# Fewer stores ahead of the first scan, and late second forms of eight tiles, in a selective-scan layer on eight cores

## The edit

Only blocks 0 to 2 still store the bf16 u weights; for the other 13 the cast DMA that `narrow_z` issues takes the u half and the z half of a block together, twice the columns, later. The 2 MB copy of `xh0` into `lnx` moves from ahead of the first scan to the second turn of the scan loop (z of blocks 1 and 2 then reads `xh0` itself). Three cast DMAs (two of `narrow_dt`, one of `narrow_z`) move from ahead of the scans into them. The second forms of tiles 0 to 7 are no longer made with the first ones, but one at a time with the blocks 8 to 15. The first half of u for blocks 0 and 1 is put between the first tiles, the diagonal matrices of blocks 0 and 1 are built with the first tiles, those of D behind the others, and the first product is made one scan at a time.

```diff
@@ -129,6 +129,21 @@
     return range(min(NT, TT + 12 * i // 7), min(NT, TT + 12 * (i + 1) // 7))
 
 
+def late(i):
+
+    return range(i - NK, i - NK + 1) if NK <= i < NJ else range(0)
+
+
+def xn_order():
+    for i in range(NJ + 1):
+        yield from late(i - 1)
+        yield from made(i - 2)[1:2]
+        yield from made(i - 1)[0:1]
+
+
+XN = {n: k for k, n in enumerate(xn_order())}
+
+
 def part(q, p):
...
         xhz = lnx.rearrange("p (a k t) -> p a k t", a=TT, k=NK)
         fbx = dl.rearrange("p a t -> p (a t)")
+        lnl = fbx.bitcast(BF16).rearrange("p (n d) -> p n d", n=4)
         fbr = [wu[0:3, 0, :], wu[0:3, 1, :]]
...
             if kind == "T":
-                return p_t[p], e_t[p], n
+                if p:
+                    return p_t[1], e_t[1], TT // 2 + XN[n]
+                if n < TT:
+                    return p_t[n % 2], e_t[n % 2], n // 2
+                return p_t[0], e_t[0], n - TT // 2
...
         def place(p, kind, n):
 
+            if kind == "T" and n < TT and p == 0:
+                return bank[2 + n % 2]
...
             def store_ln(n):
                 read_out(h, 1, "T", n)
-                h.dma_start(out=xn_sp[:, n, :], in_=zr[:, n % 3, :]).then_inc(
-                    d_xns[n % 3], 16)
+                if n < TT:
+                    h.dma_start(out=xn_sp[:, n, :],
+                                in_=wu[:, n % 2, :]).then_inc(
+                                    d_xnl[n % 2], 16)
+                    return
+                k = (n - TT) % 3
+                h.dma_start(out=xn_sp[:, n, :], in_=zr[:, k, :]).then_inc(
+                    d_xns[k], 16)
...
                     filled(h, 1, "u", i - 2)
-                h.wait_ge(d_wis[i % 2], 16 * 8)
+                if i < NJ + 3:
+                    h.wait_ge(d_wis[i % 2], 16 * (2 - i % 2))
...
@@ -520,32 +551,30 @@
             for n in range(TT):
                 h.dma_start(out=x0[:, n, :], in_=x_tm[
                     n * 128:(n + 1) * 128, :]).then_inc(d_x0[n], 16)
-                if n == 1:
+                if n == TT - 1:
                     h.dma_start(out=xpf, in_=xpw_t).then_inc(c_ld2, 16)
                     h.dma_start(out=aneg.rearrange("p j s -> p (j s)"),
                                 in_=alog_t).then_inc(c_ld2, 16)
                     h.dma_start(out=msk[:], in_=msk_t).then_inc(c_ld2, 16)
                     h.dma_start(out=fbx[0:3, 0:D], in_=fb_t).then_inc(
                         c_ld2, 16)
-                if n in (4, 7):
-                    load_w(n // 3 - 1)
-            for n in range(TT):
-                store_ln(n)
-                if n < 4:
-                    load_x(TT + n)
+                if n in (3, 5):
+                    load_w((n - 3) // 2)
+            for n in range(4):
+                load_x(TT + n)
                 if n in (0, 2):
                     load_w(2 + n // 2)
-                if n in (5, 7):
-                    store_w((n - 5) // 2)
+            for n in range(2):
+                store_w(n)
             for i in range(NJ):
-                if i == 1:
-                    load_wdt(0)
                 if i + 4 < NJ:
                     load_w(i + 4)
+                for n in late(i - 2):
+                    store_ln(n)
                 for n in made(i - 3)[1:2]:
                     store_ln(n)
-                if 1 <= i < NJ - 1:
-                    store_w(i + 1)
+                if i == 1:
+                    store_w(2)
                 for n in made(i - 2)[0:1]:
                     store_ln(n)
...
-                if i == 1:
-                    load_wdt(1)
+                if i in (2, 8):
+                    load_wdt(i // 8)
...
-            for n in made(NJ - 3)[1:2]:
-                store_ln(n)
+            for i in range(NJ, NJ + 2):
+                for n in late(i - 2):
+                    store_ln(n)
+                for n in made(i - 3)[1:2]:
+                    store_ln(n)
...
-            load_xhz()
             store_b(0)
             for g in range(8):
                 load_b(0, g)
...
+                if q == 1:
+                    load_xhz()
...
             def norm(n, src):
                 h.wait_ge(g_rr, n + 1)
-                for p in range(2):
-                    if n:
+                for p in range(2) if n >= TT else (n % 2,):
+                    if n > TT:
                         filled(h, p, "T", n - 1)
+                    elif n > 1:
+                        filled(h, 0, "T", n - 2 + (p if n == TT else 0))
+                    k = 0 if p and n >= TT else 1
                     i = h.tensor_scalar(
                         ln_tm[:, p, :], src, st[:, n, 0:1],
-                        rr[:, n, 1 - p:2 - p], ALU.subtract, ALU.mult)
+                        rr[:, n, k:k + 1], ALU.subtract, ALU.mult)
                 i.then_inc(v_nm, 1)
+
+            def norm_late(n):
+                if n == 0:
+                    h.wait_ge(v_fb, 1)
+                if n >= 4:
+                    filled(h, 1, "T", n - 4)
+                h.tensor_scalar(
...
             def cast(i):
                 h.wait_ge(d_wi[i % 4], 16 * (i // 4 + 1))
                 if i >= 2:
                     filled(h, 1, "u", i - 2)
-                    h.wait_ge(d_wis[i % 2], 16 * (i // 2))
+                    if i < 5:
+                        h.wait_ge(d_wis[i % 2], 16 * (i // 2))
...
+            def u_half(i, p):
+                filled(h, p, "u", i)
+                h.tensor_copy(
+                    upre[:, i % 2, 3 + p * HT:3 + (p + 1) * HT],
+                    place(p, "u", i)).then_inc(e_u[p], 1)
 
             def u_out(i):
                 if i >= 2:
                     filled(h, 1, "v", i - 2)
-                for p in range(2):
-                    filled(h, p, "u", i)
-                    h.tensor_copy(
-                        upre[:, i % 2, 3 + p * HT:3 + (p + 1) * HT],
-                        place(p, "u", i)).then_inc(e_u[p], 1)
+                    u_half(i, 0)
+                u_half(i, 1)
...
-                if n in (6, 8):
-                    cast(n // 2 - 3)
+                if n in (4, 5):
+                    cast(n - 4)
+                if n in (7, 8):
+                    u_half(n - 7, 0)
...
+                for n in late(i):
+                    norm_late(n)
...
-                    if s % 2 == 0:
+                    if m == 0:
+                        h.wait_ge(g_s, 4)
+                    elif s % 2 == 0 or m == 1:
                         h.wait_ge(g_b, m // 2 + 1)
...
             def tile_xn(n):
                 filled(h, 1, "T", n)
-                if n >= 3:
-                    xn_kept(h, n - 3)
-                h.activation(zr[:, n % 3, :],
-                             place(1, "T", n).bitcast(BF16),
+                if n < TT:
+                    h.wait_ge(d_fbs, 16)
+                    if n >= 2:
+                        h.wait_ge(d_xnl[n % 2], 16 * (n // 2))
+                    dst = wu[:, n % 2, :]
+                else:
+                    if n >= TT + 3:
+                        xn_kept(h, n - 3)
+                    dst = zr[:, (n - TT) % 3, :]
+                h.activation(dst, place(1, "T", n).bitcast(BF16),
                              AF.Copy).then_inc(group(1, "T", n)[1], 1)
...
-                    filled(h, 1, "z", 0)
+                    filled(h, 1, "z", 2)
...
             for n in range(TT):
                 tile_xh(n)
-                tile_xn(n)
-            h.wait_ge(c_ld2, 16 * 4)
-            an = aneg.rearrange("p j s -> p (j s)")
-            h.activation(an, an, AF.Exp).then_inc(a_c, 1)
             for i in range(1, NJ + 1):
+                for n in late(i - 1):
+                    tile_xn(n)
...
             b_out(0)
+            h.wait_ge(c_ld2, 16 * 4)
+            an = aneg.rearrange("p j s -> p (j s)")
+            h.activation(an, an, AF.Exp).then_inc(a_c, 1)
...
+            def turn(n, p, src):
+                fill(p, "T", n)
+                for k in range(NK):
+                    i = h.transpose(
+                        place(p, "T", n).bitcast(BF16)[
+                            :, k * 128:(k + 1) * 128],
+                        src[:, k * 128:(k + 1) * 128], idb[:])
+                i.then_inc(group(p, "T", n)[0], 1)
+
             def tile_t(n):
                 h.wait_ge(v_nm, n + 1)
-                for p in range(2):
-                    fill(p, "T", n)
-                    for k in range(NK):
-                        i = h.transpose(
-                            place(p, "T", n).bitcast(BF16)[
-                                :, k * 128:(k + 1) * 128],
-                            ln_tm[:, p, k * 128:(k + 1) * 128], idb[:])
-                    i.then_inc(group(p, "T", n)[0], 1)
+                if n < TT:
+                    turn(n, 0, ln_tm[:, n % 2, :])
+                else:
+                    for p in range(2):
+                        turn(n, p, ln_tm[:, p, :])
+
+            def tile_late(n):
+                h.wait_ge(v_nl, n + 1)
```

(118 more changed lines are left out.)

## What the kernel has to compute

```python
xn = _layernorm(x)                      # second form here; also the residual of the layer
s  = _L0_attn_ref(xn, ...)              # norms xn again (first form here), then:
    xz = xn2 @ in_proj_w; u, z = split(xz)
    u  = silu(depthwise_conv(u, 4 taps) + conv_b)
    Bm = (u @ x_proj_w)[..., S:]
    delta = softplus(u @ dt_proj_w + dt_proj_b)
    h  = h * exp(delta * A) + (u * delta) * Bm     # for each token; y = h.sum over states
    y  = (y + u * D_param) * silu(z)
    return y @ out_proj_w + xn
g  = silu(tanh(xn @ weight @ aux_weight1 @ aux_weight2 + bias))
return x + s * g
```

## The kernel as it stood

| what | value |
|---|---|
| median of 3 runs | 3011.45 us (3010.27 to 3084.87) |
| profiled execution, its own time | 3010.46 us |
| span of the slowest core | 3008.7 us |
| spans of the 8 cores | 2985.8 to 3008.7 us |
| busy: DVE, POOL, PE, ACT | 2641.0, 2454.5, 2342.6, 2064.0 us |
| DMA moved | 285.55 MB, mean 95 GB/s |
| first scan starts at | 251.34 us |

### Profiler output for the unedited kernel

The page is one execution under the profiler, slowest core; times in us unless marked ns, Lnnn a source line. Parts: engine busy times, 40 slices in busy tenths (PEclk is TensorE's granted clock), DMA queues, the critical chain, the costliest instruction groups (busy, mean ns, idle before and its releaser), DMA issues.

```text
span 3008.7 us, 37589 instructions; the slowest of 8 cores (2985.8 to 3008.7 us)
## 1 busy us (share of the span) xinstructions
PE 2342.6 (78%) x10048; PEld 963.0 (32%) x10048; DVE 2641.0 (88%) x1584; ACT 2064.0 (69%) x2690; POOL 2454.5 (82%) x844
## 2 busy tenths in 40 slices
PE   5976888878776777777868788788768778778789
PEld 3432333333232233222323333333323333333334
DVE  5756999999979999999889999999798998898961
ACT  5756777777767777777667777777666666666641
POOL 5767998898869888888878888888688988888842
PEclk9988999999998888888889999999879999999899
DMA  8885222233233222222132223212252232232234
GB/s 228 220 225 163 65 58 64 70 85 71 57 78 116 71 70 70 64 69 61 60 137 67 70 70 99 70 57 67 84 179 74 92 102 74 91 102 81 77 104 134
DMA packets 158371, 285.55 MB, mean 95 GB/s; under 512 B 76559, under 2 KB 78991, under 8 KB 156824
## 3 DMA queue, kind: packets, MB, share of 16 engines
q1 hardware_dynamic: 154712, 260.08, 27.5%
q0 software_dynamic: 3456, 23.07, 5.2%
HBM read 235.00 MB, written 92.15 MB: 109 GB/s over the span
## 4 chain that ended last, share of the span: by engine, by line
PE 32%; DVE 29%; issue 18%; ACT 13%; POOL 5%; DMA 3%; DVEq 1%; SPq 1%; ACTq 0%; POOLq 0%
DVE hb L855 23%; PE psf L1196 9%; PE psf L1265 7%; ACT psf L1074 6%; PE psf L1310 5%; POOL pbf L1504 4%; PE psf L1251 3%; PE psf L1298 3%; DVE dl L820 2%; PE psf L1215 2%; ACT uc L981 1%; DVE yb L833 1%; ACT L1074 1%; ACT zr L962 1%; DMA lnx<-x_tm 1%
## 5 line engine op out<-in xcount | busy, mean ns | idle before, releaser
L1504 POOL TENSOR_TENSOR pbf<-wu,brep 128x2048 bf16<-128x2048 bf16 x512 | 2076.8, 4065 | 318.1 <-DVE hb L855 298.6
L855 DVE TENSOR_TENSOR_SCAN hb<-psf,hst,pbf 128x1024 bf16<-128x1024 f32 x768 | 1749.9, 2331 | 113.6 <-ACT psf L1074 103.5
L1074 ACT ACTIVATE psf<-dl,aneg 128x1024 f32<-128x1024 f32 x1024 | 1134.4, 1113 | 453.3 <-DVE hb L855 436.7
L1265 PE MATMUL psf<-hb,idb 128*128 128x512 bf16 x2048 | 595.7, 422 | 401.7 <-DVE hb L855 401.0
L855 DVE TENSOR_TENSOR_SCAN hb<-psf,pbf 128x1024 bf16<-128x1024 f32 x256 | 568.6, 2271 | 62.5 <-ACT psf L1074 40.1
L1251 PE MATMUL psf<-uc,wdt 128*128 128x512 bf16 x2032 | 513.1, 416 | 134.3 <-ACT uc L981 128.7
L1265 PEld LDWEIGHTS psf<-hb,idb 128*128 128x128 bf16 x2048 | 188.1, 105 | 765.4 <-issue 657.4
L1196 PE MATMUL psf<-xh,win 128*128 128x512 bf16 x1536 | 392.8, 402 | 11.0 <-ACT uc L981 9.8
L1251 PEld LDWEIGHTS psf<-uc,wdt 128*128 128x128 bf16 x2032 | 211.2, 106 | 431.1 <-issue 240.7
L1215 PE MATMUL psf<-upre,cdg 128*128 128x512 bf16 x1024 | 234.9, 382 | 0.1
L1196 PEld LDWEIGHTS psf<-xh,win 128*128 128x128 bf16 x1536 | 157.4, 103 | 221.5 <-issue 66.9
(11 more groups left out here) (100 smaller groups left out, 1753.2 us busy)
## 6 DMA issues: line engine op xcount, KB each, us to landing
wdt<-wdt_sp SPq DMA_DIRECT2D x64, 512.0 KB, 3.7
win<-win_sp SPq DMA_DIRECT2D x48, 512.0 KB, 3.5
lnx<-x_tm SPq DMA_DIRECT2D x44, 512.0 KB, 4.2
brep<-b_sp SPq DMA_DIRECT2D x32, 512.0 KB, 6.3
out_tm<-lnx SPq DMA_DIRECT2D x32, 512.0 KB, 2.8
yb_sp<-yb SPq DMA_DIRECT2D x63, 256.0 KB, 3.5
cdg<-cd_sp SPq DMA_DIRECT2D x48, 256.0 KB, 3.0
sz_sp<-zr SPq DMA_DIRECT2D x48, 256.0 KB, 2.7
```

The costliest lines, as they stand in the source:

```text
L855: h.tensor_tensor_scan(hb[:, m % 8, :], decays(m), pbf[:, m // 2 % 3, s % 2, :], 0.0 if c == 0 else hst[:, j, s:s + 1], ALU.mult, ALU.add) ...
L1074: h.activation(decays(m), dl[:, q % 2, :], AF.Exp, scale=aneg[:, q % NJ, s:s + 1]).then_inc(a_da, 1)
L1265: x = h.matmul(yps[:, p * HT:(p + 1) * HT], idb[:], hb[:, m % 8, p * HT:(p + 1) * HT], start=(s == 0), stop=False)
L1504: h.tensor_tensor(pbf[:, m // 2 % 3], wu[:, q % 2, None, :].broadcast_to([128, 2, TS]), brep[:, 2 * k:2 * k + 2, :], ALU.mult).then_inc(g_ ...
```

## Timing with the edit

The kernel now needs 0.61% less time.

The changed kernel took 3001.54 us on the median against 3012.23 us before; the ratio is 0.9939 with a 95% interval of 0.9917 to 0.996, which is 12 to 25 us, and the direction and the time lie inside the forecast.

The account below looks back on a forecast made before the run. Ahead of the first scan the DMA queues bound the kernel, TensorE close behind. Head 8, tail 8 and middle 10 us start the first scan 26 us earlier, most reaching the end: 2986 us, with 2970 to 3006 holding it 8 times in 10.

Parts of the forecast that it names:

- shorter head: First tiles: the second form costs ScalarE 1.06 us per tile, so leaving eight out there gives about 8 us.
- the tail: Last block to first scan: Bm store about 2.5 us instead of 10.27, delta last input, scan start about 8 us earlier.
- 9 MB: Traffic taken out ahead of the first scan: 40 us of transfer at 224 GB/s, the most the change can give.
- The middle: Between head and tail, ahead of the first scan: of some 40 us of waits on transfers about 10 go.
- strongest case against itself: In the scans: moved casts, issued by busy GpSimd, each delay a product and loads stall first items; time 3020 us.

## Afterwards

### Why the forecast held, though its terms did not

The forecast put the gain at 26 us of first-scan start in three terms: 8 us from a shorter head (the first eight tiles with one form instead of two), 8 us from the tail between the last block and the first scan, and 10 us of the waits on transfers between, with nothing lost behind the first scan. It gave 2986 us in a range of 2970 to 3006; the median is 3001.54, and the ratio of 0.9939 (0.9917 to 0.996) is 12 to 25 us of 3012.23.

**The cause of the measured gain is the traffic taken out ahead of the first scan.** The three cuts (13 of the u stores, the 2 MB copy, three casts) alone, made in the kernel before, brought the first scan from 240.8 to 215.9 us on the mean of the cores and the time to 0.9907 of before; with the three put back into the changed kernel the first scan was at 240.2 us and the time at 0.9989 (0.9975 to 1.0003). The forecast counted 9 MB; the parts make 6.8 (13 u stores of 0.26 MB, a copy of 2.1, three casts of 1.31 together), and what the profile counts ahead of the first scan fell from 57.25 to 50.36 MB with the cuts alone and to 49.92 with the whole change. At the 228 GB/s of before, 6.9 / 0.228 = 30 us of transfers, an estimate, and 24.9 us of it came through. In queues, up to the first scan, before and then with the whole change:

```profile
DMA packets 21480, 57.25 MB, mean 228 GB/s; under 512 B 2858, under 2 KB 3146, under 8 KB 21249
...
q1 hardware_dynamic: 20865, 53.57, 72.5%
q0 software_dynamic: 592, 3.41, 12.1%
```

```profile
DMA packets 19115, 49.92 MB, mean 220 GB/s; under 512 B 2570, under 2 KB 2858, under 8 KB 19044
...
q1 hardware_dynamic: 18708, 47.56, 70.6%
q0 software_dynamic: 384, 2.10, 9.0%
```

The second queue of each is that of the casts. Before, its 3.41 MB took 12.1% of 251.3 us of 16 engines, 8.9 us for a MB, and the other queue 72.5% for 53.57 MB, 3.4 us for a MB. Bytes are counted as written, in bf16; a cast reads twice as many. By these averages, an estimate, the three casts (1.31 MB) held the engines about as long as the 13 u stores (3.4 MB). Put back alone, the casts delayed the first scan by 6.9 us, the copy by 2.6 and the u stores by 2.1; all three together cost 18.7 us. Two executions differ by some 2 us by themselves: with the copy put back, the convolutions ahead of it ended 2.3 us earlier on the mean of the cores. Counted from the end of these convolutions, the copy costs 4.9 us. So the casts are probably the largest part, the u stores and the copy cannot be ranked by their starts, and neither why a MB of stores delays the first scan so little nor whether the parts make each other worse is shown.

**The middle missed twice, in opposite directions.** The forecast said that the late forms (the second forms of tiles 0 to 7, now made with blocks 8 to 15) come back as work there, but gave that work no price. Mean times over the eight cores (us), with two convolutions as marks; the last two kernels are the one before with the cuts of traffic alone, and the changed one with this traffic put back:

| kernel | start to convolution of block 7 | to that of block 14 | to the first scan | sum |
|---|---|---|---|---|
| before | 127.3 | 85.7 | 27.9 | 240.8 |
| whole change | 115.9 | 83.1 | 22.5 | 221.5 |
| cuts of traffic alone | 126.4 | 64.9 | 24.6 | 215.9 |
| traffic put back | 115.4 | 96.6 | 28.2 | 240.2 |

In the middle column the cuts alone take out 20.8 us, twice the term; with the late forms only 2.7 us of it are left (differences are taken before rounding). The 10 us were a quarter of some 40 us of waits, and these were the lengths of two transfers in the chain that ended last (VectorE's longest wait for such a tile of x there was 8.7 us, for such a store 7.5). They were set that low because TensorE was already busy 16.13 of 20 us there. But that share was taken at a clock of 0.83 and beside waits: with the traffic cut alone, TensorE was busy 76.66 of 80 us from 130 to 210 us at a clock of 1.00, where the kernel before had 60.70 of 80 us at 0.87. Windows of the same core, before and with the traffic cuts alone:

```profile
130.00:210.00 80.00, 60.70 (x365) 30.91 (x364) 44.74 (x93) 44.55 (x102) 44.29 (x58) 0.87 0.95 216
```

```profile
130.00:210.00 80.00, 76.66 (x494) 38.72 (x493) 51.11 (x106) 63.87 (x138) 56.63 (x74) 1.00 0.87 242
```

**The head gave its time and lost more later.** The forecast took 8 us for the eight second forms; by block 7 the new head is 11.3 us ahead of the kernel before, and 11.9 with the traffic put back. No run separates the late forms from the new order there. How the lead is lost is seen on the earlier core of the first pair (core 1 with the whole change, core 0 with the traffic cuts alone): block 7's convolution starts 10.0 us earlier with the whole change than with the traffic cuts alone, and block 14's 5.3 us later. TensorE's timeline with the change (second half of block 0, blocks 7 and 14), and then with the traffic cuts alone (blocks 0, 7 and 14):

```profile
42.18 1.89 PE L1288 MATMUL psf<-upre,cdg 128*128 128x512 bf16 x8
...
111.81 3.63 PE L1288 MATMUL psf<-upre,cdg 128*128 128x512 bf16 x16
...
191.37 3.63 PE L1288 MATMUL psf<-upre,cdg 128*128 128x512 bf16 x16
```

```profile
52.99 3.41 PE L1218 MATMUL psf<-upre,cdg 128*128 128x512 bf16 x15
...
121.81 3.41 PE L1218 MATMUL psf<-upre,cdg 128*128 128x512 bf16 x15
...
186.10 3.41 PE L1218 MATMUL psf<-upre,cdg 128*128 128x512 bf16 x15
```

From block 7 to block 14 that is 79.56 / 7 = 11.4 us for a block instead of 64.29 / 7 = 9.2. What fills the difference is seen in one block of the changed kernel:

```profile
138.93 1.89 PE L1269 MATMUL psf<-uc,win 128*128 128x512 bf16 x8
142.63 0.61 PE L1231 MATMUL psf<-idb,dl 128*128 128x128 bf16 x8 [1.80 <-ACT zr L971]
143.07 1.89 PE L1269 MATMUL psf<-uc,win 128*128 128x512 bf16 x8
```

The late turning takes 0.61 us, but TensorE stands 1.80 us ahead of it: all second forms go through one PSUM bank, and ScalarE has to copy the one before out of it. In TensorE's waits from 120 to 196 us on this core (us in total, times, longest):

```profile
PE psf L1231 <- ACT zr L971: 11.7, 7, 1.8
```

Seven waits of 11.7 us in all and seven turnings of 0.61 make 16.0 us, about the 15.3 us by which these seven blocks grew. With the late forms left out of the changed kernel, the first scan started 16.5 us earlier (205.2 against 221.7 us on the four cores that ran at a like clock in both). No run gave the late forms a bank of their own. That is why the whole change gives 19.3 us on the mean of the cores and its traffic cuts alone 24.9.

**The tail was right in kind and a little too large.** From the end of the last convolution to the first scan it took 251.34 - 230.06 = 21.3 us on the slowest core, and takes 226.80 - 211.72 = 15.1 now: 6.2 us instead of 8, and 5.5 on the mean of the cores. With the copy put back alone this stretch grew from 14.4 to 19.3 us on the mean. The forecast held that without the copy the Bm store would take 2.5 us, so that delta and not the load of Bm would be the last input. The store took 5.81 us, and the first product still waited 1.75 us for the load behind delta's product. Loads of weights and diagonal matrices of 1.5 MB are issued just ahead of the store in both kernels; that they hold it was not tried.

**Nothing was lost behind the first scan.** The forecast's strongest case against itself was that casts moved into the scans would hold GpSimd's products. From the first scan to the end of the slowest core it took 2757.4 us before, 2756.4 with the change and 2757.0 with the traffic cuts alone, and GpSimd is busy 2452.9 us instead of 2454.5. With parts of the traffic put back it took up to 2759.6 us; within these 3 us the start of the first scan passes to the end.

In sum, the mechanism was right, traffic ahead of the first scan, and the sizes were not: on the mean of the cores the head gave 11.3 us instead of 8, the middle 2.7 instead of 10 and the part behind it 5.3 instead of 8, together 19.3 instead of 26. In the middle 20.8 us from the transfers were nearly undone by the late forms, which the forecast had left without a price; that the time still fell into the range owes something to luck.

### What to carry to other kernels

Where a stretch is held by transfers and a later stage has a DMA share of a tenth, moving bytes is worth more than the busy engines suggest, because their clock and their waits recover with it; price what moves by the engine time of its queue, as a cast here took 2.6 times as long for a MB written as the plain transfers. Work that moves from an early wait into a later stretch has to be priced there by the buffer that it needs, and not by its own length: 0.61 us of turning cost over 2 us a block here, most of it a wait for one shared PSUM bank. Test the parts of a combined change two by two: here one part made all of the gain and the other, good in the head, gave back more than it saved at the first scan.

### What the runs showed of the hardware

The cores of one kernel do not reach the first scan together. Before, the pairs of cores 0/1, 2/3, 4/5 and 6/7 started at 231.13/251.34, 233.11/248.94, 235.82/247.45 and 233.91/245.09 us, with pair means of 239.5 to 241.6. The first 220 us of cores 0 and 1, the kernel before:

```profile
0.00:220.00 220.00, 170.38 (x1098) 90.99 (x1099) 146.23 (x305) 150.19 (x332) 148.98 (x192) 0.98 0.90 250
```

```profile
0.00:220.00 220.00, 160.29 (x1010) 85.69 (x1011) 145.13 (x302) 136.50 (x309) 143.42 (x184) 0.94 0.86 223
```

At much the same DMA share, 0.90 and 0.86, one core moves 250 GB/s and the other 223. The sums of the four pairs are 473, 476, 468 and 475 GB/s. In six more kernels of this case every one of these pairs again holds one early and one late core, 4.8 to 17.0 us apart; which of the two is early changes (core 0 before, core 1 with the change). The Trainium skill, "HBM Reference", Specifications (TRN2), says that the two cores of a domain share its bandwidth. No run here had one core of a pair idle, so it is not shown that this sharing makes one of the two late. With the change the last core starts at 228.30 us instead of 251.34, 23.0 us, and the mean 19.3 us.
